# A gated delta-rule layer: the causal term of the decay exponents moves into unused rows of the log-decay product, and the stages get a new order

## The chip, the cores and the metric

One core of a Trainium2 chip runs the whole program. The metric is device time in microseconds (us) of one execution; lower is better. The engines are TensorE (PE), VectorE (DVE), ScalarE (ACT), GpSimd (POOL) and SyncE (SP), which only issues transfers here.

## The reference, cut to what matters

The input x has 4 sequences of 512 positions and 256 features. After a layer norm, it goes through an attention branch `s` and a feed-forward branch `g`, and the output is `x + s * g`. The attention branch is a gated delta rule with 16 query heads over 4 key/value heads of size 128:

```
qkv = silu(causal_conv4(x @ qkv_w.T));  q, k normalized
alpha = exp(log_sigmoid(x @ gk_w.T) / 16);  beta = sigmoid(x @ b_w.T)
step:  S = S * alpha;  delta = (v - k @ S) * beta;  S = S + outer(k, delta);  o = q @ S
s = (rms_norm(o) * out_norm_w * silu(x @ g_w.T)) @ o_w.T
```

The kernel does not step through positions. It takes chunks of 128 positions, in which the steps become matrix products with a decay matrix: for a key position s and a query position t of one chunk and head, that matrix is exp(G[t] - G[s] + log beta[s]) where s <= t, and 0 where s > t. G is the running sum of log alpha. The change is about how the exponent is put together, before the exp.

## The kernel before, in words

An iteration n is one sequence and one group of 4 heads that share a key and a value: NI = 16 iterations, each over NC = 4 chunks c. The work of an iteration is cut into named stages, and `ORDER` (lines 76 to 90) gives for each of the four engines the order of its stages in one *body*; the program runs 17 bodies and a short one ahead. Each engine works through its own list strictly in that order, and the engines meet through counters (`wait`, line 66). In body k the stages that begin with L or R work on iteration k (Ra3, Rb3, Rc3 and their like with index 3 on k - 1), FN, FS, OT and OUT on k - 1, and all the others on k + 1.

The stages that matter here:

- P0 to P5 (line 437) project k, v and the four q heads into a PSUM bank; ACT copies them out (651, 652), DVE adds three convolution taps Ca, Cb, Cc (798), ACT takes a tanh (H, 664) and DVE finishes the silu (816). G0 to G3 are the four gates.
- SK (472, 738, 826, 1059) is the norm of k. GR, GT are the Gram matrix of the keys (447, 455, 683, 833), TK, TV transposes of k and v (468).
- E0 to E3 (`exponent`, 489) build the exponent of one chunk for 4 heads, 128 x 512 numbers, on PE; ACT takes the exp (700).
- BB0 to BB3 (849) multiply both on DVE into the blocks BP. SP stores the 32 x 32 diagonal blocks of BP to DRAM (1096) and reads them back in another layout (`blkB`, 1101).
- IV0 to IV2 (1038) invert the blocks on POOL in 31 dependent steps of two instructions. SP stores the result (1106) and places it into U with 8 transfers (1116). Lt (860) on DVE waits for those and transposes; Lc, Ld, Le, Lf merge the blocks into the whole inverse.
- QR1 to QR3: PE spreads a row of G over the partitions (496), ACT takes its exp into the single buffer `gr` (702), POOL multiplies it into the queries (1031). QK0 to QK3 are the query-key products (500, 842).
- Ra, Rb, Rc, Rd (559 to 606) are the recurrence over chunks; Rk (1074) scales the keys for it on POOL. OT and OUT (506, 514) write the output.

PSUM: stages that need a bank for a moment share 3 banks in turn (`ring`, 109). A stage waits until the reader of the stage three uses earlier in PE's order has finished (`wait_bank`, 399). So the order of PE also sets who waits for whose bank.

The exponent in the kernel before takes two bf16 matmuls into one bank, each 128 x 512. The first (493) multiplies an identity `idb` with a causal matrix `cau` (0 or -1e30), repeated for 4 heads. The second (494) adds `HX` times `GX`, which have 128 rows of which only 15 hold something: rows 0 to 2 of GX hold G in three bf16 parts against ones in HX, rows 3 to 14 of HX hold log beta - G in three parts for each of 4 heads against a head indicator in GX. Two transfers per iteration (`row_parts`, 388) load these rows from DRAM; ACT issues them at QR3, in the middle of its list before, ahead of G3.

Of the kernel before, what the change touches and what calls it, by code (L numbers as in the profile page):

```python
# [24 lines left out]
P = 128  # L25
# [49 lines left out]

ORDER = dict(
    pe="""
        Ra3 P0 P1 Rb3 P2 Rc3 SK E0 E1 TV GR Lc0 E2 E3 GT TK Ld0 P3 Le0 OT0 P4 Lf0 Lc1 OT1 Rb0 OUT0
        Ld1 Rd0 P5 Rc0 OT2 OUT1 Ra1 OT3 OUT2 Rb1 G0 Le1 G1 SQ0 Rc1 QK0 SQ1 SQ2 Rd1 SQ3 Lf1 QR1 Ra2
        QK1 OUT3 Rb2 QK2 QK3 Rd2 QR2 Rc2 G2 QR3 G3""".split(),  # L80
    act="""
        P0 P1 H0 Rb3 SK P2 H1 Rc3 E0 E1 Ro3 TV GS E2 Lc0 E3 TK FS0 P3 Le0 FS1 H2 Lf0 P4 Lc1 Rb0 FS2
        H3 FS3 P5 Rc0 Ro0 H4 H5 Rb1 SQ0 G0 SQ1 G1 SQ2 Le1 SQ3 Rc1 Lf1 Ro1 QR1 Rb2 Rc2 QR2 G2 Ro2 QR3
        G3""".split(),
    dve="""
        Ra3 Ca0 Cb0 Cc0 Ca1 H0 Cb1 Cc1 Ca2 SK H1 Lt Rs3 FN Cb2 GT Ld0 BB0 BB1 BB2 BB3 Cc2 OT0 Ca3 H2
        Cb3 Cc3 OT1 OUT0 Ca4 Ld1 Cb4 H3 Cc4 Rd0 Ca5 OT2 OUT1 Cb5 Ra1 H4 Cc5 OT3 OUT2 H5 G0 G1 Rs0
        QK0 Rd1 SQ3 Ra2 OUT3 QK1 QK2 Rs1 QK3 Rd2 G2 Rs2 G3""".split(),
    pool="""
        Rk0 Rk1 SK FN Rk2 IV0 IV1 IV2 QR1 QR2 QR3""".split())  # L90
# [78 lines left out]
def attention_kernel(nc, x, wa, cw, bgk, wo, onw, w1t, w2t, w3t, cst, rows, diag, tri_d, out):  # L169
    ctx = ExitStack()  # L170
    with ctx:
# [7 lines left out]
        xnT = sb("xnT", [P, KD, NB * SEQ])  # L179
        acc = sb("acc", [P, NB * NC * D])  # L180
        cs = sb("cs", [P, C_ALL])
        cau = sb("cau", [P, P], BF16)
        idb = sb("idb", [P, P], BF16)
        one3 = sb("one3", [P, P], BF16)
        HX = sb("HX", [P, NC, P], BF16)
        GX = sb("GX", [P, NC, HG * P], BF16)
        eG, eGC, wK = sb("eG", [P, NI * 16]), sb("eGC", [P, NI * 16]), sb("wK", [P, NI * 16])
        wv = sb("wv", [P, 1])
# [61 lines left out]
        with nc.Block() as block:  # L250
# [18 lines left out]
            @block.gpsimd  # L269
            def _(pool):  # L270
                for t in (T32, X32, X64, HX, GX):
                    pool.memset(t[:], 0.0).then_inc(s_init, 1)
                pool.memset(acc[:, :], 0.0).then_inc(s_init, 1)
                pool.memset(T64[:, :], 0.0).then_inc(s_init, 1)
                for t in U:
                    pool.memset(t[:, :], 0.0).then_inc(s_init, 1)
                pool.memset(nhalf[:, :], -0.5).then_inc(s_init, 1)
                pool.wait_ge(s_c, 32)
                pool.wait_ge(s_init, 10)
                for c in range(NC):  # L280
                    pool.tensor_copy(GX[:, c, :], c0[:, C_IND - C_ALL:C_IND - C_ALL + 512]).then_inc(s_init, 1)
                    pool.tensor_copy(HX[:, c, :], c0[:, C_THREE - C_ALL:C_THREE - C_ALL + P]).then_inc(s_init, 1)
                pool.tensor_copy(cau[:, :], c0[:, C_CAU - C_ALL:C_CAU - C_ALL + P]).then_inc(s_init, 1)
                pool.tensor_copy(one3[:, :], c0[:, C_THREE - C_ALL:C_THREE - C_ALL + P]).then_inc(s_init, 1)
                pool.tensor_copy(idb[:, :], ident).then_inc(s_init, 1)

            @block.vector
            def _(dve):
# [81 lines left out]
            ks=3, rr=3, y=4, ye=4, o=4, oe=4, su=3, s=3, kh=3, o2=4, sr=4, fx=1, nf=1, fs=4, otp=4, ot=4,  # L370
            outp=4, acc=4).items()}
        C["outp"].start = 1
        for name, per in dict(wkv=1, wq=1, wg=1, cl=1, wol=1, rowl=2, dgw=4, dgr=1, eye=1, tuw=1, ur=8).items():
            C[name] = Count(sem(name + "_dma"), per, 16)

        def weights(eng, n, name, lo, hi):
# [57 lines left out]
        with nc.Block() as block:  # L434
            @block.tensor
            def _(pe):
# [842 lines left out]
```

## Time and profile before

| | |
|---|---|
| median of 3 runs | 1266.62 us (1265.91 to 1267.82) |
| the profiled execution's own time | 1269.09 us |
| its span, first to last instruction | 1267.3 us |
| busy share PE / DVE / ACT / POOL | 93% / 63% / 49% / 51% |
| mean granted TensorE clock | 0.968 of full speed |
| mean DMA rate | 52 GB/s |

The span is divided into a preparation without iterations (to about 40 us), the bodies, and the rest of the feed-forward branch (from about 1150 us). Busy times of matmuls overlap, because they are pipelined; the distance from the start of one stage to the start of the next tells more than the busy time of one. A bracket at the end of a timeline row says how long the engine stood idle ahead of it and what ended that. A row with x8 stands for eight instructions of one kind in a row, and its second column is then the time of all of them.

### The profile page before, as it was taken

To read this page: it belongs to the slowest core of one execution; us is meant where nothing else is said; L and a number is where in the kernel's file an instruction comes from. 1 tells how busy PE (TensorE), PEld (TensorE's weight loads), DVE (VectorE), ACT (ScalarE), POOL (GpSimd) and SP (SyncE) were. 2 spreads that over 40 slices of the span, in tenths; PEclk is the share of its full clock that TensorE was granted. 3 is DMA by queue.
4 is the path that set the end of the run, shared out by engine and by line. 5 is a ranking of instruction groups with operands and counts; after the bars stand their busy time and mean duration, and the time that the engine had idled before them with its cause. 6 is when DMAs were issued, how large, how long until landed. Compare 5 with 4: busy or idle time off the path is not lost. (4 is left out here: it accounts for less than half of the span.)

```text
span 1267.3 us, 21457 instructions
## 1 busy us (share of the span) xinstructions
PE 1175.6 (93%) x7202; PEld 833.4 (66%) x7202; DVE 800.8 (63%) x1622; ACT 615.0 (49%) x1269; POOL 648.2 (51%) x1233
## 2 busy tenths in 40 slices
PE   3775899999999999999999999999999999888998
PEld 3533667676767676767676776767676767675665
DVE  5453667585858584949495858585867676464333
ACT  1333456464646474747373737473737464422111
POOL 5045455656565647473838383838383747351400
PEclk9687899999999999999999999999999999899999
DMA  3011212222222212112121212121212121300111
GB/s 120 32 51 42 51 43 51 59 52 60 52 59 51 59 51 60 51 52 59 49 62 33 66 41 66 43 68 40 71 35 60 51 47 43 99 18 2 36 49 46
DMA packets 98136, 66.00 MB, mean 52 GB/s; under 512 B 75568, under 2 KB 83056, under 8 KB 98032
## 3 DMA queue, kind: packets, MB, share of 16 engines
q1 hardware_dynamic: 87583, 43.93, 13.2%
q10 hardware_dynamic: 10449, 20.74, 5.6%
q8 instruction: 57, 0.93, 0.3%
q14 instruction: 47, 0.39, 0.1%
HBM read 53.77 MB, written 10.88 MB: 51 GB/s over the span
## 5 line engine op out<-in xcount | busy, mean ns | idle before, releaser
L443 PE MATMUL bank<-xnT,wt 128*128 128x512 f32 x640 | 310.7, 614 | 29.5 <-ACT gr L706 21.5
L798 DVE SCALAR_TENSOR_TENSOR taps<-taps,cwt 128x511 f32<-128x511 f32 (+2 forms) x288 | 225.4, 788 | 29.5 <-ACT taps L652 26.6
L1050 POOL TENSOR_TENSOR blkt<-blkU,blkB 128x126 f32<-128x126 f32 (+22 forms) x496 | 201.2, 406 | 55.8 <-DMA blkB<-diag 18.2
L1053 POOL TENSOR_TENSOR blkU<-blkU,blkt 128x126 f32<-128x126 f32 (+22 forms) x496 | 205.1, 414 | 38.8
L443 PEld LDWEIGHTS bank<-xnT,wt 128*128 128x128 f32 x640 | 114.4, 194 | 142.5 <-issue 96.0
L1079 POOL TENSOR_TENSOR Kh<-Kn,wk 128x512 f32<-128x512 f32 x48 | 49.3, 1041 | 189.3 <-PE bank L604 189.3
L519 PE MATMUL bank<-wot,OT 128*128 128x256 f32 x512 | 122.1, 382 | 0.0
L821 DVE SCALAR_TENSOR_TENSOR SG<-th,bank 128x512 f32<-128x512 f32 x64 | 44.0, 688 | 114.1 <-ACT th L674 114.1
L519 PEld LDWEIGHTS bank<-wot,OT 128*128 128x128 f32 x512 | 94.8, 192 | 18.1 <-issue 7.5
L1059 POOL TENSOR_TENSOR rk<-kx,nhalf 128x4 f32<-128x4 f32 x16 | 22.6, 1414 | 148.5 <-DVE kx L826 148.5
L651 ACT COPY taps<-bank 128x512 f32<-128x512 f32 x96 | 55.6, 580 | 83.7 <-DVE QT L816 43.5
L757 ACT ACTIVATE OB<-OB,fo 128x128 f32<-128x128 f32 x256 | 81.3, 390 | 23.9 <-POOL fo L1072 23.5
L594 PE MATMUL bank<-RY,PT 128*128 128x128 f32 x512 | 92.1, 277 | 0.0
L664 ACT ACTIVATE th<-taps 128x512 f32<-128x512 f32 x96 | 59.8, 623 | 62.9 <-DVE taps L798 62.9
L592 PE MATMUL bank<-S,QT 128*128 128x128 f32 x384 | 78.1, 286 | 7.0 <-ACT RY L728 6.7
L594 PEld LDWEIGHTS bank<-RY,PT 128*128 128x128 f32 x512 | 76.0, 194 | 7.2 <-issue 7.2
L1072 POOL TENSOR_TENSOR fo<-fx,nhalf 128x16 f32<-128x16 f32 x16 | 52.5, 3284 | 53.5 <-DVE fx L920 53.5
L1036 POOL TENSOR_TENSOR QT<-QT,gr 128x512 f32<-128x512 f32 x48 | 61.1, 1273 | 25.6 <-ACT gr L706 25.6
L890 DVE SCALAR_TENSOR_TENSOR RY<-bank,sR,Vn 128x128 f32<-128x128 f32 x192 | 53.8, 343 | 31.6 <-PE bank L569 31.6
L485 PEld LDWEIGHTS bank<-cs,sqr 128*128 128x128 f32 x512 | 63.6, 192 | 15.3 <-issue 15.3
L906 DVE SCALAR_TENSOR_TENSOR S<-S,dec,bank 128x128 f32<-128x128 f32 x128 | 35.9, 343 | 59.3 <-PE bank L604 31.4
L592 PEld LDWEIGHTS bank<-S,QT 128*128 128x128 f32 x384 | 60.2, 194 | 19.6 <-ACT RY L728 18.9
(190 smaller groups left out, 2302.2 us busy)
## 6 DMA issues: line engine op xcount, KB each, us to landing
wt<-in_wa ACTq DMA_DIRECT2D x31, 512.0 KB, 3.7
wot<-in_wo SPq DMA_DIRECT2D x16, 512.0 KB, 3.6
blkB<-diag SPq DMA_DIRECT2D x16, 512.0 KB, 4.0
diag<-BP SPq DMA_DIRECT2D x64, 64.0 KB, 2.0
blkU<-in_cst SPq DMA_DIRECT2D x16, 256.0 KB, 2.9
tri_d<-blkU SPq DMA_DIRECT2D x16, 256.0 KB, 2.0
U<-tri_d SPq DMA_DIRECT2D x128, 32.0 KB, 2.8
wt<-in_wa ACTq DMA_DIRECT2D x15, 256.0 KB, 2.6
```

The source lines that it names most:

```text
L443: mm = pe.matmul(bank(name)[:, :], wt[:, t if t < 6 else t - 4, kk, :], xnT[:, kk, bass.ds((n // NG) * SEQ, SEQ)], start=(kk == 0), stop=( ...
L485: mm = pe.matmul(bank("SQ0")[:, 4 * c + h:4 * c + h + 1], sqr[c % 2][:, h * P:(h + 1) * P], cs[:, C_ONES:C_ONES + 1], start=True, stop=True)
L519: mm = pe.matmul(bank(f"OUT{c}")[:, 0:D], OT[c % 2][:, h * P:(h + 1) * P], wot[:, h, :], start=(h == 0), stop=(h == HG - 1))
L592: pe.matmul(bO[:, h * P:(h + 1) * P], heads(QT[p], c)[:, h, :], S[:, h * P:(h + 1) * P], start=True, stop=False)
L594: mm = pe.matmul(bO[:, h * P:(h + 1) * P], heads(PT[p], c)[:, h, :], RY[:, h * P:(h + 1) * P], start=(c == 0), stop=True)
L651: act.copy(xr[t % 2][:, :], bank(f"P{t}")[:, :])
L664: act.activation(th[t % 2][:, :], cacc[t % 2][:, :], ACT.Tanh, scale=0.5).then_inc(C["th"].sem, 1)
L757: last = act.activation(o, o, ACT.Identity, scale=fo[:, 4 * c + h:4 * c + h + 1])
L798: dve.scalar_tensor_tensor(a[:, d:SEQ], b[:, 0:SEQ - d], cwt[:, t, 3 - d:4 - d], a[:, d:SEQ], ALU.mult, ALU.add).then_inc(C["conv"].sem, 1)
L1036: pool.tensor_tensor(q, q, gr[:, :], ALU.mult).then_inc(C["qt"].sem, 1)
L1050: pool.tensor_tensor(t, col, row, ALU.mult).then_inc(sub.sem, 1)
L1053: pool.tensor_tensor(u, u, t, ALU.subtract).then_inc(sub.sem, 1)
```

## The change

E0 to E3 no longer use `cau` and `idb`, and both tiles are gone. Each chunk now has two versions of the stationary matrix, HX[:, c, 0] and HX[:, c, 1], for the positions 0 to 63 and 64 to 127 of the queries. GX gets a pattern in its rows 64 to 127 that was zero: row 64 + r is 1 where the query position modulo 64 is r. The same rows of HX hold 0 or -1e30 (r against the key position), so that one product gives the decay terms and the causal term at once. Two matmuls of 256 columns each (every head's first or second 64 positions) replace two of 512. The 12 rows of HX that change from iteration to iteration are now loaded twice, so `row_parts` issues three transfers where it issued two. `ORDER` is a new list for all four engines.

```
-        Ra3 P0 P1 Rb3 P2 Rc3 SK E0 E1 TV GR Lc0 E2 E3 GT TK Ld0 P3 Le0 OT0 P4 Lf0 Lc1 OT1 Rb0 OUT0
-        Ld1 Rd0 P5 Rc0 OT2 OUT1 Ra1 OT3 OUT2 Rb1 G0 Le1 G1 SQ0 Rc1 QK0 SQ1 SQ2 Rd1 SQ3 Lf1 QR1 Ra2
-        QK1 OUT3 Rb2 QK2 QK3 Rd2 QR2 Rc2 G2 QR3 G3""".split(),
+        P0 Ra3 P1 Rb3 P2 Rc3 SK Lc0 TK E0 Ld0 E1 E2 GR Le0 TV P3 GT Lf0 Lc1 E3 P4 Rb0 OT0 P5 Rd0 Ld1
+        Rc0 OT1 OUT0 Le1 Ra1 OT2 OUT1 Rb1 QR1 Lf1 Rc1 OT3 G0 Rd1 OUT2 G1 G2 SQ0 Ra2 SQ1 SQ2 OUT3 SQ3
+        G3 Rb2 QK0 QK1 Rc2 QK2 QR2 QK3 QR3 Rd2""".split(),
     act="""
-        P0 P1 H0 Rb3 SK P2 H1 Rc3 E0 E1 Ro3 TV GS E2 Lc0 E3 TK FS0 P3 Le0 FS1 H2 Lf0 P4 Lc1 Rb0 FS2
-        H3 FS3 P5 Rc0 Ro0 H4 H5 Rb1 SQ0 G0 SQ1 G1 SQ2 Le1 SQ3 Rc1 Lf1 Ro1 QR1 Rb2 Rc2 QR2 G2 Ro2 QR3
-        G3""".split(),
+        P0 P1 Rb3 H0 SK P2 Rc3 Lc0 TK E0 H1 Ro3 E1 E2 GS Le0 P3 TV Lf0 E3 FS0 Rb0 H2 Lc1 FS1 P4 H3
+        FS2 Rc0 P5 Le1 FS3 Rb1 H4 QR1 H5 G0 SQ0 SQ1 Rc1 G1 G2 Lf1 SQ2 Ro0 SQ3 Ro1 G3 Rb2 Rc2 Ro2 QR2
+        QR3""".split(),
     dve="""
-        Ra3 Ca0 Cb0 Cc0 Ca1 H0 Cb1 Cc1 Ca2 SK H1 Lt Rs3 FN Cb2 GT Ld0 BB0 BB1 BB2 BB3 Cc2 OT0 Ca3 H2
-        Cb3 Cc3 OT1 OUT0 Ca4 Ld1 Cb4 H3 Cc4 Rd0 Ca5 OT2 OUT1 Cb5 Ra1 H4 Cc5 OT3 OUT2 H5 G0 G1 Rs0
-        QK0 Rd1 SQ3 Ra2 OUT3 QK1 QK2 Rs1 QK3 Rd2 G2 Rs2 G3""".split(),
+        Ra3 Ca0 Cb0 Cc0 Ca1 H0 Lt Cb1 Cc1 SK Ld0 H1 Rs3 Ca2 Cb2 FN Cc2 GT BB0 BB1 BB2 BB3 Ca3 OT0 H2
+        Cb3 Cc3 Ld1 Rd0 H3 OT1 Ca4 Cb4 Ra1 OUT0 OT2 Cc4 OUT1 Ca5 H4 Cb5 Cc5 H5 OT3 G0 Rd1 OUT2 G1
+        Rs0 Ra2 G2 OUT3 SQ3 Rs1 QK0 G3 QK1 QK2 QK3 Rd2 Rs2""".split(),
     pool="""
-        Rk0 Rk1 SK FN Rk2 IV0 IV1 IV2 QR1 QR2 QR3""".split())
+        Rk0 SK Rk1 FN Rk2 IV0 IV1 IV2 QR1 QR2 QR3""".split())
...
-        HX = sb("HX", [P, NC, P], BF16)
+        HX = sb("HX", [P, NC, 2, P], BF16)
...
-            eng.dma_start(HX[3:15], rows[256 + 16 * n:272 + 16 * n].rearrange("(c h) a t -> (h a) c t", h=HG)
-                          ).then_inc(C["rowl"].sem, 16)
+            for u in range(2):
+                eng.dma_start(HX[3:15, :, u, :], rows[256 + 16 * n:272 + 16 * n].rearrange("(c h) a t -> (h a) c t", h=HG)
+                              ).then_inc(C["rowl"].sem, 16)
...
-                    wait(pe, C["rowl"], n, 2)
+                    wait(pe, C["rowl"], n, 3)
                     wait_bank(pe, f"E{c}", n)
-                    b = bank(f"E{c}")
-                    pe.matmul(b[:, :], idb[:, :], cau[:, :].unsqueeze(1).to_broadcast([P, HG, P]), start=True, stop=False)
-                    pe.matmul(b[:, :], HX[:, c, :], GX[:, c, :], start=False, stop=True).then_inc(C["ep"].sem, 1)
+                    def late(a):
+                        return a.rearrange("p (h u t) -> p u h t", h=HG, u=2)
+                    for u in range(2):
+                        mm = pe.matmul(late(bank(f"E{c}")[:, :])[:, u], HX[:, c, u, :], late(GX[:, c, :])[:, u], start=True, stop=True)
+                    mm.then_inc(C["ep"].sem, 1)
...
+    r = p - 64
+    c[:, C_HXA:C_HXA + P] = np.where(p < 64, p < 3, np.where((t >= 64) | (t > r), -1e30, 0.0))
+    c[:, C_HXB:C_HXB + P] = np.where(p < 64, p < 3, np.where((t >= 64) & (t - 64 > r), -1e30, 0.0))
...
+    turn = np.arange(HG * P)[None, :] % 64
+    c[:, C_IND:C_IND + HG * P] = np.where(p < 64, (p >= 3) & (p < 15) & ((p - 3) // 3 == head), turn == r)
```

The rest of the diff sets up these constants on POOL ahead of the bodies: HX is filled from 256 columns where it was 128, and the two copies into `cau` and `idb` are gone. The names and lines of all other stages stay.

## Rows read from the trace of the kernel before

**Rows 1.** Windows view, one period: us, then busy us (instructions) per engine, clock, DMA.
```profile
255.00:320.00 65.00, 63.68 (x415) 45.77 (x415) 45.07 (x91) 36.51 (x77) 37.60 (x74) 1.00 0.21 55
```

**Rows 2.** Timeline of POOL: start us, us; QR1 of the first and last iteration.
```profile
105.49 1.26 POOL L1036 TENSOR_TENSOR QT<-QT,gr 128x512 f32<-128x512 f32 x1
...
1081.75 1.27 POOL L1036 TENSOR_TENSOR QT<-QT,gr 128x512 f32<-128x512 f32 x1
```

**Rows 3.** Timeline of POOL in one period, around the inversion.
```profile
625.81 1.28 POOL L1036 TENSOR_TENSOR QT<-QT,gr 128x512 f32<-128x512 f32 x1
...
629.94 1.27 POOL L1036 TENSOR_TENSOR QT<-QT,gr 128x512 f32<-128x512 f32 x1 [0.79 <-ACT gr L706]
...
659.55 1.04 POOL L1079 TENSOR_TENSOR Kh<-Kn,wk 128x512 f32<-128x512 f32 x1 [11.53 <-PE bank L604]
660.54 0.68 POOL L1050 TENSOR_TENSOR blkt<-blkU,blkB 128x31 f32<-128x31 f32 x1
```

**Rows 4.** Timeline of VectorE, same period: end of the blocks, and a slow tap.
```profile
645.18 1.12 DVE L833 SCALAR_TENSOR_TENSOR gr<-bank,rk,cs 128x128 f32<-128x128 f32 x4
...
650.42 0.41 DVE L858 TENSOR_TENSOR BP<-PT,gr 128x256 f32<-128x256 f32 x1
...
659.65 1.48 DVE L798 SCALAR_TENSOR_TENSOR taps<-taps,cwt 128x510 f32<-128x510 f32 x1
```

**Rows 5.** Timeline of SP's transfers, same period; then landing times of blkB and U.
```profile
627.91 5.14 SPq L1116 DMA_DIRECT2D U<-tri_d  x8
650.86 1.96 SPq L1096 DMA_DIRECT2D diag<-BP  x4
...
656.02 0.57 SPq L1101 DMA_DIRECT2D blkB<-diag  x1
...
DMA to landing us min/median/max: 3.8/4.0/4.2
...
DMA to landing us min/median/max: 2.0/2.8/4.4
```

**Rows 6.** Timeline of TensorE, same period, from G3 to the end of GT.
```profile
627.85 1.98 PE L443 MATMUL bank<-xnT,wt 128*128 128x512 f32 x4 [0.79 <-ACT gr L706]
629.67 1.02 PE L569 MATMUL bank<-S,KT 128*128 128x512 f32 x2
630.53 3.60 PE L443 MATMUL bank<-xnT,wt 128*128 128x512 f32 x8
...
637.21 0.49 PE L592 MATMUL bank<-S,QT 128*128 128x128 f32 x2 [0.45 <-ACT RY L728]
637.53 0.39 PE L594 MATMUL bank<-RY,PT 128*128 128x128 f32 x2
637.75 0.39 PE L592 MATMUL bank<-S,QT 128*128 128x128 f32 x2
...
640.12 0.38 PE L494 MATMUL bank<-GX,HX 128*128 128x512 bf16 x1
640.34 0.38 PE L493 MATMUL bank<-cau,idb 128*128 128x512 bf16 x1
...
642.40 1.15 PE L533 MATMUL bank<-T,BP 128*64 128x64 f32 x16
643.48 0.39 PE L493 MATMUL bank<-cau,idb 128*128 128x512 bf16 x1
...
644.86 0.63 PE L468 MATMUL bank<-cs,KT 128*128 128x128 f32 x4
```

**Rows 7.** Timeline of ScalarE, same period: the last QR exp, its transfers, P0.
```profile
629.26 0.60 ACT L706 ACTIVATE gr<-bank 128x512 f32<-128x512 f32 x1 [0.46 <-POOL QT L1036]
...
629.65 0.32 ACTq L393 DMA_DIRECT2D HX<-rows  x1
...
632.49 0.59 ACT L651 COPY taps<-bank 128x512 f32<-128x512 f32 x1 [1.82 <-PE bank L443]
632.97 0.69 ACT L652 ACTIVATE taps<-bank,cwt 128x512 f32<-128x512 f32 x1
```

More of the change, by code:

```diff
@@ L44 @@
 C_ALL = 384
-C_CAU, C_IND, C_THREE, C_TRI = C_ALL, C_ALL + P, C_ALL + P + HG * P, C_ALL + (2 + HG) * P
+C_HXA, C_HXB, C_IND, C_THREE, C_TRI = C_ALL, C_ALL + P, C_ALL + 2 * P, C_ALL + (2 + HG) * P, C_ALL + (3 + HG) * P
 C_END = C_TRI + P
@@ L181, in attention_kernel @@
         cs = sb("cs", [P, C_ALL])
-        cau = sb("cau", [P, P], BF16)
-        idb = sb("idb", [P, P], BF16)
         one3 = sb("one3", [P, P], BF16)
-        HX = sb("HX", [P, NC, P], BF16)
+        HX = sb("HX", [P, NC, 2, P], BF16)
         GX = sb("GX", [P, NC, HG * P], BF16)
@@ L281, in _ @@
                     pool.tensor_copy(GX[:, c, :], c0[:, C_IND - C_ALL:C_IND - C_ALL + 512]).then_inc(s_init, 1)
-                    pool.tensor_copy(HX[:, c, :], c0[:, C_THREE - C_ALL:C_THREE - C_ALL + P]).then_inc(s_init, 1)
-                pool.tensor_copy(cau[:, :], c0[:, C_CAU - C_ALL:C_CAU - C_ALL + P]).then_inc(s_init, 1)
+                    pool.tensor_copy(HX[:, c], c0[:, C_HXA - C_ALL:C_HXA - C_ALL + 2 * P].rearrange("p (u t) -> p u t", u=2)
+                                     ).then_inc(s_init, 1)
                 pool.tensor_copy(one3[:, :], c0[:, C_THREE - C_ALL:C_THREE - C_ALL + P]).then_inc(s_init, 1)
-                pool.tensor_copy(idb[:, :], ident).then_inc(s_init, 1)
             @block.vector
@@ L372, in attention_kernel @@
         C["outp"].start = 1
-        for name, per in dict(wkv=1, wq=1, wg=1, cl=1, wol=1, rowl=2, dgw=4, dgr=1, eye=1, tuw=1, ur=8).items():
+        for name, per in dict(wkv=1, wq=1, wg=1, cl=1, wol=1, rowl=3, dgw=4, dgr=1, eye=1, tuw=1, ur=8).items():
             C[name] = Count(sem(name + "_dma"), per, 16)
@@ L1236, in constants @@
     c[:, C_STR:C_STR + P] = p < t
-    c[:, C_CAU:C_CAU + P] = np.where(p <= t, 0.0, -1e30)
+    r = p - 64
+    c[:, C_HXA:C_HXA + P] = np.where(p < 64, p < 3, np.where((t >= 64) | (t > r), -1e30, 0.0))
+    c[:, C_HXB:C_HXB + P] = np.where(p < 64, p < 3, np.where((t >= 64) & (t - 64 > r), -1e30, 0.0))
     head = np.arange(HG * P)[None, :] // P
-    c[:, C_IND:C_IND + HG * P] = (p >= 3) & (p < 15) & ((p - 3) // 3 == head)
+    turn = np.arange(HG * P)[None, :] % 64
+    c[:, C_IND:C_IND + HG * P] = np.where(p < 64, (p >= 3) & (p < 15) & ((p - 3) // 3 == head), turn == r)
     c[:, C_THREE:C_THREE + P] = p < 3
```

## The prediction

> **What bounds the kernel now.** The chain of waits is no help here: its pieces all lie behind 1170 us, in the feed-forward rest. So I read the windows first, to see whether one engine is full. Over one period of 65 us TensorE is busy 63.68 us, at full clock [rows 1]. That looks like a kernel bound by TensorE, but 1.24 us of idle time stand in that period (0.79 ahead of G3, 0.45 ahead of Rc3 [rows 6]), so something else holds it up a little in every iteration. The second view is the timeline of POOL. The inversion ends where QR1's product starts: 105.49 us in the first iteration and 1081.75 in the last [rows 2], fifteen periods of 65.08 us. What lies between two such ends is a loop through all engines, and its legs add up to the period [rows 3 to 6]:
>
> - from the end of one inversion (625.81) to G3 on TensorE (627.85), which waits for the exp of QR2 to free its bank: 2.04 us;
> - G3 to the end of GT, that is the start of TK at 644.86: 17.01 us of TensorE's own list;
> - GT's scaling on DVE (645.18), Ld0's copies, BB0 to BB3, done at 650.83: 5.97 us;
> - to the inversion's start at 660.54: 9.71 us. SP's block store is issued at 650.86, `blkB` at 656.02, and lands 4.0 us later at 660.02; the key scaling Rk2 ends at about the same time;
> - the inversion, to 690.81 (625.81 plus a period): 30.27 us.
>
> The sum is 65.00. So the period is a loop: inversion, QR, projections, Gram matrix, blocks, DRAM, inversion. TensorE is full because the second leg, and nearly all its other work, lies inside it. A change gains only what shortens this loop, and only until TensorE's own list is longer.
>
> **The change part by part.** *The halved exponent.* A matmul of 512 bf16 columns takes 0.22 us from start to start (640.12 to 640.34 [rows 6]). Each E stage is two of these now; two of 256 columns would be 0.217. No row has 256 bf16 columns. The nearest is an f32 matmul of 128 columns, which streams in two instructions: L592 and L594 alternate every 0.22 us with two instructions each (637.53, 637.75 [rows 6]), 0.11 us per instruction, weights exchanged each time. I take 0.11, hence 0.217 us less per chunk; the other end is no saving at all, if output in runs of 64 columns cost the full pitch. Per iteration TensorE has 4 x 0.217 = 0.87 us less, over 16 iterations 13.9 us. The Trainium skill's page "TensorE: Matmul & The Clock Gate", section "Back-to-back issue gap", speaks against this: it gives sustained spacings of 131 ns at 512 columns and 81 ns at 128, so fewer columns save less than their share. The trace does not agree at 512 columns (0.22 us).
>
> *The order, as the loop sees it.* The first leg now ends at P1: in the new list of banks P1 takes the one that QR3 held (P0 takes QK3's). QR3's exp starts 3.45 us after the inversion and takes 0.60 [rows 3, 7], so P1 can start 4.10 us after it, where G3 started after 2.04. That is 2.06 us later, but much less is left on TensorE up to GT. Against the second leg of before: G3 and P0 leave and P3 enters, one projection less, -1.82; Ra3 lies ahead of P1, -0.86; four E of 0.434 become three of 0.217 (E3 moves behind GT), -1.09; the wait ahead of Rc3 and its surroundings, -0.55 (P2's 1.81 from 634.85 ends at 636.66, Rc3 starts at 637.21); about 0.15 between E1 and TV, where no idle time is printed; TK enters, +0.50; Ld0 and Le0 enter, 1.08 each as Lc0 (642.40 to 643.48), +2.16 [rows 6]. Two new waits: Ld0 follows Lc0 with only TK and E0 (0.70 us) between them, while ACT needs 0.2 us of delay and two copies of 0.39 for it, +0.33; Le0 waits for DVE's three copies of Ld0 (1.34 us) behind E1, E2 and GR, +0.20. That makes 15.73 us. The third leg loses Ld0's copies, which now lie before GT: 0.2 delay, GT's 1.12, eight block products of 0.34, together 4.1 us. The fourth leg no longer ends with Rk2, because Rd0 moves from behind P4 and Ld1 to right behind P5 and comes 3 us ahead of `blkB`: 660.02 - 650.83 = 9.2 us. The inversion stays at 30.27. Sum: 4.10 + 15.73 + 4.1 + 9.2 + 30.27 = 63.4 us.
>
> *TensorE's own list.* 65.00 less 1.24 of printed idle and 0.87 of E is 62.9; with the two new waits 63.4. So both limits lie together, and neither gives more than 1.6 us per period.
>
> *ACT's and DVE's path beside it.* P0 goes ahead of Ra3, but ACT copies it behind QR3, and QR3's transfers are now three. They are issued while the exp runs, the second in 0.32 us [rows 7], so the third holds ACT until 1.0 us after the exp started; then P0's copy and scaling (1.17 us from 632.49 to the end of 633.66 [rows 7]), three taps, tanh, silu, square. That lands about 0.38 us before SK is due on TensorE. POOL's Rk0 (1.04 us) follows QR3's product, which ends 5.4 us after the inversion, and so lies beside the first tap. In the trace a tap beside such a product took 1.48 us in place of 0.74 [rows 3, 4]. Of these 0.74 us 0.38 are covered, 0.35 reach the loop. The lower bound of this price is 0, if they miss each other; the upper is the whole Kh, 1.04. The Trainium skill's page "SBUF — State Buffer", section "SBUF: two separate sides", calls the shared port an exclusive lock under which the loser blocks for the whole instruction; by that the tap could lose all of 1.04, the period would be 0.3 longer than by the row. I take 0.35: period 63.75.
>
> *The third transfer itself* lands far ahead of E0, which comes more than 8 us behind P1. It costs nothing but its issue.
>
> *Lt*, moved up on DVE ahead of Cb1, Cc1, SK and Ld0, waits for U. The eight transfers are issued from 2.1 to 7.2 us after the inversion, the last starting at 6.6, and land after 2.0 to 4.4 [rows 5]: 8.6 to 11.0. The new order wants Lt at 4.10 + 5.15 = 9.25 and can bear 0.44 more. At the median, 2.8, it is 9.4: free. At the worst it costs 1.3.
>
> *Ends.* Ahead of the loop: GT waits behind P3, but TensorE stood still there for VT anyway; I count 0. Behind the last inversion Ra3 no longer stands behind G3 (1.82 us at 627.85 [rows 6]): -2.
>
> **Sum.** 15 x (65.00 - 63.75) = 18.8, and 2: 20.8 us off. The profiled execution had 1269.09 us, so that would be 1248.3; it lay 2.5 us above the median of the runs, 1266.62. From the median: 1246 us.
>
> **The rivals.**
> 1. *The short matmuls cost as much as the long ones* (runs of 64 columns, or a floor under the spacing). For it: no row of 256 columns. Against: the 0.11 us spacing above. Then the three E in the second leg take 0.65 more and TensorE's list 0.87: 64.3 to 64.6 with the tap; I take 64.5. 15 x 0.5 + 2 = 9.5: 1257 us.
> 2. *ACT becomes the first leg's end*, and nothing is gained. P0's copy stands behind three issues and three waits on POOL's products; if the issues take 0.5 us each, and the lock catches two taps instead of one, the path to SK is 0.6 + 0.74 longer, and the loop 65.0. For it: both engines are in order, 0.38 us of slack. Against: the issues shown took 0.3. 1265 us.
> 3. *Slower: Lt blocks DVE.* Place: Lt, behind which SK's small step, Ld0 and H1 queue, for which TensorE waits in E1, Le0 and TV. Price: every us that U lands later than 9.7 us after the inversion goes into the period. It decides from 10.95, where the loop is 65.0 again. Weights for the next k and v are issued at P1, in the midst of U's transfers; 2.6 us behind them makes 12.0, a period of 66.05, 15 x 1.05 = 16, less 2: 1281 us. For it: the worst U took 4.4 us. Against: in the period shown weights are also issued among U's transfers, and DVE does not wait for U there.
>
> **How the numbers follow.** Forecast 0.70, rival 1 0.10, rival 2 0.09, rival 3 0.09, the rest 0.02. The forecast's own range runs from 1238 (period 63.4 with no lock and 4 us at the end) to 1256 (period 64.4). A measurement of this kernel can tell 0.2%, 2.5 us, from no change. Faster: forecast and rival 1, and a part of rival 2, 0.82; same, most of rival 2, 0.08; slower, rival 3 and the rest, 0.10. The range takes the forecast and rival 1 and leaves out rivals 2 and 3: 1236 to 1260.
>
> **What would show it.** E0 to E2 with instructions 0.11 us apart; the inversion's ends 63.4 to 64.1 us apart; P1, not G3, waiting for an exp of `gr`, about 4.1 us after the inversion's end; short waits at Ld0 and Le0; the inversion starting 9.2 us after the last block product, on `blkB`; one tap of 1.2 to 1.5 us beside Rk0. Wrong it would be if DVE waited at Lt for U, if SK on TensorE waited for the square of k by more than a us, or if the inversion's ends stayed 65 us apart.

## The result, and the profile after

The changed kernel takes 1235.97 us (median of 4 runs, 1229.84 to 1242.47) against 1266.26 us (1264.05 to 1267.82) for the kernel before on the same chip: ratio 0.9761, 95% interval 0.9734 to 0.9789, 30.3 us less. The forecast was 1246, and the time lies just below the low end of its range, 1236. The profiled execution, 1229.84 us, was the fastest of the four.

| profiled execution | before | after |
|---|---|---|
| span, us | 1267.3 | 1228.0 |
| up to the first QR1 product | 105.49 | 106.53 |
| fifteen periods, QR1 to QR1 | 976.26 | 944.17 |
| from the last QR1 to the end | 185.55 | 177.30 |

So 32.1 of the 39.3 us of these two executions come out of the periods (65.08 to 62.94 us in the mean; the forecast had 18.8 us there), 8.25 out of the end (forecast 2), and the start lost 1.0. The rows of after that answer to [rows 1]: windows view of one period (us, then busy us of each engine, clock, DMA).

```profile
255.00:320.00 65.00, 64.93 (x428) 47.94 (x428) 47.60 (x97) 38.01 (x81) 37.72 (x74) 1.00 0.20 55
```

By this view TensorE is idle 0.07 us, where [rows 1] leave 1.32 (65.00 less 63.68; 1.24 of it was printed as waits). The view of what TensorE waited for between 400 and 900 us (us in total, times, longest) has two lines for eight periods:

```profile
PE bank L466 <- DVE VT L816: 0.4, 1, 0.4
PE bank L533 <- DVE T L866: 0.2, 1, 0.2
```

In the period shown nothing but TensorE's own list sets the pace. It is not so in all of them. Of the thirteen steady periods of this execution (from 190 us on, each from the first gram transpose, a matmul of GT, to the next) five take 62.27 to 62.29 us, and four have a stretch of lower TensorE clock and take 63.95 to 63.97. The other four take 62.67 to 63.00 at full clock: in these `blkB` is issued 4.8 us or more behind `diag`, or lands 4.0 us or more after its issue (3.8 in the five), the inversion ends late, and TensorE waits at SK or behind it, in one of them 0.37 us for V. There the loop sets the pace. POOL's timeline, against [rows 2, 3]: QR1 of the first, of two middle and of the last iteration, and between the middle ones QR3's product, Rk2 and the first step of an inversion.

```profile
106.53 1.26 POOL L1036 TENSOR_TENSOR QT<-QT,gr 128x512 f32<-128x512 f32 x1
...
294.53 1.28 POOL L1036 TENSOR_TENSOR QT<-QT,gr 128x512 f32<-128x512 f32 x1
...
298.66 1.27 POOL L1036 TENSOR_TENSOR QT<-QT,gr 128x512 f32<-128x512 f32 x1 [0.79 <-ACT gr L706]
...
323.21 1.04 POOL L1079 TENSOR_TENSOR Kh<-Kn,wk 128x512 f32<-128x512 f32 x1 [5.45 <-PE bank L604]
326.68 0.24 POOL L1050 TENSOR_TENSOR blkt<-blkU,blkB 128x31 f32<-128x31 f32 x1 [2.42 <-DMA blkB<-diag]
...
356.83 1.26 POOL L1036 TENSOR_TENSOR QT<-QT,gr 128x512 f32<-128x512 f32 x1
...
1050.70 1.26 POOL L1036 TENSOR_TENSOR QT<-QT,gr 128x512 f32<-128x512 f32 x1
```

As forecast, Rk2 is no longer the last: it ends at 324.25, and the inversion waits 2.42 us for `blkB`. SP's issues of that period, against [rows 5]:

```profile
319.11 1.96 SPq L1096 DMA_DIRECT2D diag<-BP  x4
321.17 0.43 SPq L1099 DMA_DIRECT2D blkU<-in_cst  x1
322.69 0.57 SPq L1101 DMA_DIRECT2D blkB<-diag  x1
```

`blkB` is issued 3.58 us behind `diag`, where [rows 5] have 5.16. TensorE's timeline from P1 to the stage behind GT, against [rows 6]:

```profile
299.55 1.88 PE L441 MATMUL bank<-xnT,wt 128*128 128x512 f32 x4
...
308.11 0.38 PE L493 MATMUL bank<-GX,HX 128*128 128x256 bf16 x2
308.54 1.14 PE L541 MATMUL bank<-U,X 128*64 128x64 f32 x16
309.61 0.61 PE L493 MATMUL bank<-GX,HX 128*128 128x256 bf16 x4
310.06 1.06 PE L450 MATMUL bank<-KT 128*128 128x128 f32 x8
...
314.98 1.15 PE L555 MATMUL bank<-U,X 128*64 128x64 f32 x16
```

E1 and E2 together take 0.45 us (309.61 to 310.06), 0.11 for each product of 256 columns. E0 alone takes 0.43 (308.11 to 308.54); from E0 to Ld0 it is 0.53 with the old exponent in the same order (the run *order alone* below), so of the 0.22 us that E0 saves only 0.10 comes through; Ld0 isn't ready earlier. VectorE, against [rows 4] (four taps, the scaling of GT, the last block product), and ScalarE, against [rows 7] (QR3's exp, the two new transfers, P0's copy):

```profile
300.80 2.97 DVE L798 SCALAR_TENSOR_TENSOR taps<-taps,cwt 128x511 f32<-128x511 f32 x4
...
315.09 1.13 DVE L833 SCALAR_TENSOR_TENSOR gr<-bank,rk,cs 128x128 f32<-128x128 f32 x4
...
318.66 0.42 DVE L858 TENSOR_TENSOR BP<-PT,gr 128x256 f32<-128x256 f32 x1
```

```profile
297.99 0.60 ACT L706 ACTIVATE gr<-bank 128x512 f32<-128x512 f32 x1 [1.47 <-POOL QT L1036]
...
298.37 0.85 ACTq L391 DMA_DIRECT2D HX<-rows  x2
299.33 0.59 ACT L651 COPY taps<-bank 128x512 f32<-128x512 f32 x1 [0.75 <-PE bank L441]
```

The legs of the loop in this period, as the prediction named them:

| leg | forecast | measured |
|---|---|---|
| inversion's end to P1 | 4.10 | 5.02 (294.53 to 299.55; the exp ended at 298.59, P1 comes when TensorE gets to it) |
| P1 to the end of GT | 15.73 | 15.43 (to 314.98) |
| to the last block product | 4.1 | 4.10 (to 319.08) |
| to the inversion | 9.2 | 7.60 (to 326.68) |
| the inversion | 30.27 | 30.15 (to 356.83) |

### The profile page after: what moved, and what is told of

Same layout as the page of the kernel before. It is cut to its first block and busy times, and to the rows that moved or that the text cites. A ratio compares the mean times of both kernels' runs of the same rounds, so it can differ in the third digit from the quotient of the medians.

```text
span 1228.0 us, 21471 instructions
## 1 busy us (share of the span) xinstructions
PE 1153.3 (94%) x7202; PEld 839.4 (68%) x7202; DVE 804.8 (66%) x1622; ACT 610.5 (50%) x1269; POOL 642.9 (52%) x1231
## 5 line engine op out<-in xcount | busy, mean ns | idle before, releaser
L1050 POOL TENSOR_TENSOR blkt<-blkU,blkB 128x126 f32<-128x126 f32 (+22 forms) x496 | 195.3, 394 | 95.8 <-DMA blkB<-diag 58.2
L798 DVE SCALAR_TENSOR_TENSOR taps<-taps,cwt 128x511 f32<-128x511 f32 (+2 forms) x288 | 217.9, 761 | 21.7 <-ACT taps L652 17.1
L1053 POOL TENSOR_TENSOR blkU<-blkU,blkt 128x126 f32<-128x126 f32 (+22 forms) x496 | 209.8, 423 | 38.9
L519 PE MATMUL bank<-wot,OT 128*128 128x256 f32 x512 | 128.0, 395 | 0.0
L674 ACT ACTIVATE th<-bank 128x512 f32<-128x512 f32 x64 | 38.2, 597 | 145.5 <-PE bank L441 145.5
L1059 POOL TENSOR_TENSOR rk<-kx,nhalf 128x4 f32<-128x4 f32 x16 | 16.3, 1018 | 166.7 <-DVE kx L826 166.7
L846 DVE SCALAR_TENSOR_TENSOR PT<-bank,rk,PT 128x512 f32<-128x512 f32 x64 | 48.0, 750 | 77.5 <-PE bank L503 77.5
L483 PEld LDWEIGHTS bank<-cs,sqr 128*128 128x128 f32 x512 | 66.1, 196 | 15.9 <-issue 14.8
L1036 POOL TENSOR_TENSOR QT<-QT,gr 128x512 f32<-128x512 f32 x48 | 60.9, 1270 | 27.3 <-ACT gr L706 27.3
L912 DVE TENSOR_REDUCE so<-o 128x4 f32<-128x512 f32 x64 | 43.4, 679 | 42.2 <-ACT o L751 42.1
```

The source lines that it names most:

```text
L483: mm = pe.matmul(bank("SQ0")[:, 4 * c + h:4 * c + h + 1], sqr[c % 2][:, h * P:(h + 1) * P], cs[:, C_ONES:C_ONES + 1], start=True, stop=True)
L519: mm = pe.matmul(bank(f"OUT{c}")[:, 0:D], OT[c % 2][:, h * P:(h + 1) * P], wot[:, h, :], start=(h == 0), stop=(h == HG - 1))
L798: dve.scalar_tensor_tensor(a[:, d:SEQ], b[:, 0:SEQ - d], cwt[:, t, 3 - d:4 - d], a[:, d:SEQ], ALU.mult, ALU.add).then_inc(C["conv"].sem, 1)
L1036: pool.tensor_tensor(q, q, gr[:, :], ALU.mult).then_inc(C["qt"].sem, 1)
L1050: pool.tensor_tensor(t, col, row, ALU.mult).then_inc(sub.sem, 1)
L1053: pool.tensor_tensor(u, u, t, ALU.subtract).then_inc(sub.sem, 1)
```

## The experiments

A period below is the distance between the first gram transposes (the matmuls of GT) of successive iterations on TensorE; "typical" is the value that repeats where TensorE's clock stays at 2.4 GHz. Many executions have stretches of 3.41 us (or twice that) at 1.2 GHz, and a period with one is up to 1.7 us longer. Stretches are counted from 190 us to the last such transposes, in the profiled execution. The kernel before ran beside each group of them: 1267.37, 1266.28, 1264.76 and 1266.32 us.

| kernel | median, us (lowest to highest) | ratio to before, 95% | typical period | stretches |
|---|---|---|---|---|
| before | 1266 | | 64.98 | 2 |
| after | 1235.97 (1229.84 to 1242.47) | 0.9761 (0.9734 to 0.9789) | 62.28 | 4 |
| after, again | 1234.41 (1234.01 to 1235.94) | 0.9761 (0.9737 to 0.9785) | 62.64 to 62.68 (one of 62.29) | 4 |
| order alone | 1238.92 (1233.75 to 1243.58) | 0.9778 (0.9745 to 0.9812) | 62.90 | 5 |
| exponent alone | 1266.19 (1263.13 to 1269.67) | 1.0002 (0.9982 to 1.0021) | 64.73 | 2 |
| old order, Rd0 early | 1265.23 (1261.15 to 1269.84) | 0.9990 (0.9969 to 1.0010) | 64.05 | 5 |
| the two above together | 1264.56 (1260.04 to 1266.13) | 0.9983 (0.9967 to 0.9998) | 63.85 | 5 |
| after, Rd0 late | 1267.67 (1262.65 to 1272.87) | 1.0018 (1.0000 to 1.0035) | 65.06 | 2 |
| after, squares bf16 | 1228.43 (1227.79 to 1232.86) | 0.9702 (0.9672 to 0.9732) | 61.64 to 62.1 | 0 |
| after, squares apart | 1237.33 (1231.92 to 1237.62) | 0.9775 (0.9745 to 0.9804) | 62.90 | 0 |
| after, two rows | 1232.10 (1225.15 to 1237.44) | 0.9734 (0.9671 to 0.9797) | 62.28 to 62.43 | 3 |
| squares bf16, two rows | 1218.12 (1216.38 to 1219.28) | 0.9620 (0.9575 to 0.9664) | 60.9 to 61.3 | 1 |
| squares bf16, ring turned | 1258.87 (1255.15 to 1262.16) | 0.9954 (0.9937 to 0.9971) | 62.35 | 10 |
| the same, Lc0 to Le0 late | 1316.66 (1313.56 to 1320.39) | 1.0410 (1.0367 to 1.0452) | 68.0 (nearly all with a stretch) | 17 |

**After, again.** No edit.

> The changed kernel as it is, timed once more. Theory A (TensorE's own list sets the period, so every stretch at 1.2 GHz is paid in full): the times again differ by several us from execution to execution, and they order by the mean granted clock, about 0.15 to 0.2 us for each 0.0001 of it, round 1236 us; the executions of the kernel before, whose TensorE has room, stay within 4 us. Theory B (the spread has nothing to do with the clock): no order by the clock. Theory C (the spread was chance of the first four): all within 4 us.

All within 2 us, and no order by the clock: 1234.01 at 0.968, 1234.41 at 0.964, 1235.94 at 0.969. Theory C has it; the first four runs do order by the clock, but that does not repeat. In this run's profiled execution the loop sets the pace in eight of the nine periods without a stretch.

**The order alone.** The exponent of before in the changed kernel, with its two transfers instead of three (the lines are shortened):

```
-  for u in range(2):
-      mm = pe.matmul(late(bank(f"E{c}")[:, :])[:, u], HX[:, c, u, :], late(GX[:, c, :])[:, u], start=True, stop=True)
+  pe.matmul(b[:, :], idb[:, :], cau[...].to_broadcast([P, HG, P]), start=True, stop=False)
+  pe.matmul(b[:, :], HX[:, c, :], GX[:, c, :], start=False, stop=True)
```

> The new order of the stages with the old exponent (two matmuls of 512 columns for each chunk, one load of HX). Theory A (TensorE's list of 62.2 us sets the new period): each of the four exponents costs 0.22 us more on TensorE, 0.87 us a period, nothing hides it: 63.1 us a period, 13 us more than the changed kernel, about 1249 us, and TensorE still without idle time in a steady period. Theory B (the forecast's loop over inversion and exponent sets the period): three of the four exponents lie in the loop, 0.65 us a period, about 1246 us, and TensorE waits somewhere in each period. Theory C (the exponent was beside the point, the order alone gave the gain): about 1236 us.

The windows view of one period of it:

```profile
438.08:500.99 62.91, 62.51 (x413) 46.36 (x415) 45.05 (x90) 36.27 (x78) 37.46 (x73) 1.00 0.21 56
```

62.90 us against 62.28: where TensorE's list sets the pace, the exponent is worth 0.62 us a period, not 0.87 (against the periods of 62.67 it is 0.2). About 0.11 is given back at Ld0, as said above, 0.10 at TV, which waits for V, and 0.02 at Le0. In the medians that is 3 to 4.5 us, within the spread of the runs. Neither A's 13 nor C's 0 us, nor B, in which TensorE would wait in each period; the order gives nearly all of the gain: 64.98 to 62.90 us, the pauses of TensorE of before. Which of the moves in the new order gives how much was not tried, except for Rd0's place below.

**The exponent alone.** The changed kernel with the four lists of `ORDER` as they were.

> The old order of the stages with the new exponent. Theory A (the old period was the chain inversion, exp on ScalarE, TensorE's list from G3 to Rd0, third transfer of Rk2, inversion; all four exponents lie in that list): 0.87 us less a period, 64.1 us, 13 us in all, about 1253 us. Theory B (the forecast's loop, through the gram product, the diagonal blocks and their transfer): all four exponents come ahead of the gram transposes there too, so the same 13 us, unless the blocks' transfer sets the start of the inversion, which then starts on it and not on Rk2. Theory C (saved TensorE time is given back at the next wait): 1266 us.

Theory C, nearly: 0.25 us a period. What TensorE waited for between 400 and 900 us (in the kernel before: 5.5 for the exp, none for V):

```profile
PE bank L441 <- ACT gr L706: 7.7, 8, 1.0
PE bank L466 <- DVE VT L816: 2.9, 7, 0.4
```

What TensorE saves ahead of TV and G3 it largely waits there: in eight periods 2.2 us more at G3 and 2.9 more at TV, 0.6 a period of the 0.87. My theory of the old loop was incomplete: by these waits it has links through QR2's exp and through VectorE (V's convolution) that a shorter TensorE list doesn't move.

**The old order, Rd0 early.**

```
-        Ld1 Rd0 P5
+        Rd0 Ld1 P5
```

> The kernel before with one stage moved: TensorE does Rd0 ahead of Ld1 and not behind it, 1.08 us earlier. Theory A (in the kernel before the inversion starts on Rk2, which waits for Rd0, and the transfer of the diagonal blocks lands up to 2 us earlier except in some 5 of 16 periods, where it is held up): the inversion starts 1.08 us earlier in about 10 periods and some 0.5 us earlier in the others, 64.1 us a period, 13 us less, about 1253 us (1250 to 1256). Theory B (the forecast's: transfer and Rk2 end at about the same time in every period, so the transfer takes over): at most 0.5 us a period, 1259 us or more. Theory C (the chain is elsewhere): 1266 us.

The period goes as A says, 64.98 to 64.05, and POOL's timeline shows the inversion still right behind Rk2:

```profile
724.20 1.04 POOL L1079 TENSOR_TENSOR Kh<-Kn,wk 128x512 f32<-128x512 f32 x1 [10.26 <-PE bank L604]
725.20 0.24 POOL L1050 TENSOR_TENSOR blkt<-blkU,blkB 128x31 f32<-128x31 f32 x1
```

The time follows by 1 to 2 us at most, where fifteen such periods would give 14. Five stretches at 1.2 GHz where the kernel before has two, which make their periods 1.4 to 3.2 us longer. The mean period of the last twelve is 64.80 against 65.07.

**Both of these together**, Rd0 early and the new exponent in the old order:

> The old order with Rd0 ahead of Ld1 and with the new exponent, so that of the new order only Rd0's place is there. Theory A (the old order has further waits of TensorE, for V's convolution, for RY, for X32, some 1.2 us, and saved exponents are partly given back there): 63.5 us an undisturbed period, 62.3 in the changed kernel; half-clock stretches as in the old order with Rd0 early; 1255 to 1260 us. Theory B (the two edits add up in full): 63.2 us, 1240 us. Theory C (neither is worth anything in the old order): 1266 us.

63.85, near A; 1264.56. So in the old order 1.13 us a period are to be had, and hardly any of it reaches the median; the mean granted clock of these runs is 0.954 to 0.966, of before's 0.968 to 0.975.

**After, Rd0 late.**

```
-  P5 Rd0 Ld1 Rc0 OT1 OUT0 Le1 Ra1
+  P5 Ld1 Rc0 OT1 OUT0 Rd0 Le1 Ra1
```

> The changed kernel with TensorE's Rd0 4.2 us later (behind OUT0, not ahead of Ld1), so that Rk2 ends 1.4 us behind the landing of the diagonal blocks, which now starts the inversion. Theory A (TensorE's list sets the undisturbed period of 62.3 us, and the loop over the inversion runs beside it with 0.8 us to spare): 0.6 us more a period, 62.9, with a wait of TensorE in each, some 9 us in all, 1243 to 1246 us. Theory B (the forecast's loop with its 9.2 us leg sets the period): the full 1.4 us a period, 21 us, about 1256 us. Theory C (the loop has room to spare): 1235 us.

2.8 us a period, more than any theory had. POOL's timeline:

```profile
330.65 1.04 POOL L1079 TENSOR_TENSOR Kh<-Kn,wk 128x512 f32<-128x512 f32 x1 [10.09 <-PE bank L604]
331.65 0.69 POOL L1050 TENSOR_TENSOR blkt<-blkU,blkB 128x31 f32<-128x31 f32 x1
```

The period shown takes 64.67 us: from the first gram transpose (317.25) to the inversion 14.40, where the changed kernel has 12.12 to 12.23 in most of its periods (314.45 to 326.68 in the one shown above); the inversion 30.80 (to 362.45), where it has 30.15 to 30.26, which I can't explain; and 19.47 from there to the next gram transpose. The typical periods of 65.06 have the same first two legs and 19.85 in the third, since TensorE also waits 0.4 to 0.5 us for V at TV. With 19.85 the changed kernel's own legs are 12.13 + 30.25 + 19.85 = 62.23, against its list of 62.28. So the loop of the changed kernel has 0.05 us to spare beside TensorE's list, not 0.8, and 0.45 where V isn't late. Loop and list are a tie.

**Squares as bfloat16.**

```
-  pe.matmul(bank("SQ0")[...], sqr[c % 2][:, h * P:(h + 1) * P], cs[:, C_ONES:C_ONES + 1], ...)
+  pe.matmul(bank("SQ0")[...], sq16[c % 2][:, h * P:(h + 1) * P], one1[:, 0:1], ...)
...
```

(SK and the activations that write the squares change in the same way.)

> The changed kernel with the squares of K and Q kept as bfloat16, so that each of the 20 one-column products of a period is one pass and not two. Theory A (TensorE's list sets the period down to the loop): 20 x 0.11 = 2.2 us off the list, of which the loop (61.5 us, less 0.4 for the K sums in it) lets 1.2 through: 61.1 us a period, TensorE waits about 1 us in each, 15 to 18 us less, 1217 to 1221 us. The half-clock stretches, which in all kernels so far begin right behind these one-column products, become rarer. Theory B (something else than TensorE sets 62.3): 1235 us.

A, at a third to a half of its size: 6 to 7.5 us less than the changed kernel. TensorE now waits; the largest of its waits between 194 and 900 us:

```profile
PE bank L444 <- ACT gr L709: 11.1, 11, 1.7
PE bank L444 <- DVE SG L824: 7.7, 11, 0.7
```

1.0 us in each period is P1 waiting for QR3's exp, the wait that the forecast named. Lc0 waits too, 0.55 us a period in the mean, for Lt's result T. Periods in which `blkB` lands late take 62.9 us and more against 61.64; a full TensorE no longer covers the delay, of which the changed kernel's periods of 62.84 and 63.00 show about half. The stretches at 1.2 GHz in the steady part are gone.

**Squares apart.**

```
-  G1 G2 SQ0 Ra2 SQ1 SQ2 OUT3 SQ3 G3
+  G1 SQ0 G2 SQ1 Ra2 SQ2 OUT3 SQ3 G3
```

> The changed kernel with the four groups of one-column products of Q apart (a wide product between any two of them); the same work. Theory A (the half-clock stretches of the steady part, 3 to 5 in an execution at one place of the period, right behind two adjacent groups, come of these groups standing together): no such stretch at that place, no periods of 64 us, 4 x 1.7 us less, about 1228 us, unless Ra2, now 0.9 us later, costs as much. Theory B (the stretches come of something else): as many of them, 1235 us.

A for the stretches (none from 190 to 1100 us), but the period is 62.90: G3 now waits for SQ0's bank, among others.

```profile
PE bank L441 <- DVE eq L839: 2.1, 8, 0.3
```

That is 0.27 of the 0.62 us a period. 15 x 0.6 us replace 4 x 1.7 us of half clock.

**Two rows**, in the changed kernel and in the one with bfloat16 squares: the exp of QR2 gets a second tile (the edit is shortened; POOL's product reads that tile, and SK's square waits until it has):

```
-  wait(act, C["qt"], n, c - 1)
-  act.activation(gr[:, :], bank(f"QR{c}")[:, :], ACT.Exp)
+  wait(act, C["sqp"], n, 4) if c == 2 else wait(act, C["qt"], n, c - 2)
+  act.activation((sqr[1] if c == 2 else gr)[:, :], bank(f"QR{c}")[:, :], ACT.Exp)
```

> The changed kernel with a second tile for the decay rows (the second row's exponential goes into a tile of squares that is free by then), so that the second exponential is done ahead of the end of the inversion and the third waits for the first product only: the bank that P1 takes is free 2 us earlier. Theory A (TensorE's list of 62.3 us sets the undisturbed period, the loop through P1 is a few tenths below it): undisturbed periods as before, 62.3, the in-between ones of 62.7 to 63.0 gone, 3 us less at most, 1231 to 1236 us. Theory B (the forecast's: the loop sets it): 0.5 us or more less a period, 1227 us or less.

> The kernel with squares in bfloat16 and the same second tile for the decay rows. Theory A (there the loop sets the period, and P1's wait for the third exponential is one of two links, Lc0's wait for the transposed inverse the other): P1's wait goes, Lc0's grows by what it can't give, 61.2 to 61.5 us an undisturbed period, about 1222 us. Theory B (P1 is the only link): TensorE's list, 60.1 us, 1207 us. Theory C (the landing of the diagonal blocks alone sets it): 1228 us.

In the changed kernel the typical period stays at 62.28 to 62.43, though P1's link is 2 us looser: theory A, P1's link is not what binds. Periods of 62.89 to 63.04 remain too, those in which `blkB` comes late. With bfloat16 squares the same edit takes 10 us off, to 1218.12. TensorE's waits between 190 and 1000 us there:

```profile
PE bank L536 <- DVE T L873: 15.1, 13, 2.0
PE bank L444 <- DVE SG L828: 9.1, 13, 0.7
```

P1's wait is gone, and Lc0's for T, Lt's result, is 1.2 us a period; VectorE itself waits at Lt 0.94 us a period for U. Theory A again, both links are as said. This is the fastest version.

**The ring turned** (P1 takes a bank of QK3; QR2 ahead of QK2), then also Lc0, Ld0, Le0 later:

```
-    return uses + [None] * (-len(uses) % BANKS)
+    at = [u[0] for u in uses].index("P2") + 1
+    return uses[:at] + [None] * (-len(uses) % BANKS) + uses[at:]
-    QK2 QR2 QK3 QR3 Rd2
+    QR2 QK2 QK3 QR3 Rd2
```

> The kernel with squares in bfloat16, and TensorE's ring of banks turned so that P1 takes a bank that the products QK3 free and no longer the one of the third decay row, whose exponential ended 0.1 us before P1 in it (QR2 goes ahead of QK2 on TensorE for that). Theory A (in that kernel the loop over the inversion sets the period, and P1's wait for the exponential is one of two links, the other being the loaded inverse, its transposes on VectorE and Lc0, where TensorE waits 0.4 us): the wait of P1 goes, that of Lc0 grows, 61.2 to 61.4 us an undisturbed period, about 1222 us. Theory B (P1's bank is the only link): TensorE's list, 60.1 us, 1205 us. Theory C (no link): 1228 us.

> As the kernel with the ring turned, and Lc0, Ld0 and Le0 one or two stages later on TensorE, ScalarE and VectorE, so that both links have 1 us of room. Theory A (then TensorE's list binds, 62.3 less the 2.2 us of the squares): 60.1 to 60.5 us an undisturbed period, 1207 to 1212 us. Theory B (a third link is close behind, the transfer of the diagonal blocks): above 61 us, with TensorE waiting, 1220 us or more.

Both fall. With QR2 three places ahead of QR3, QR3 takes QR2's bank and waits for its exp:

```profile
301.96 0.39 PE L502 MATMUL bank<-GX,one 128*128 128x512 bf16 x1 [2.38 <-ACT gr L710]
```

I had cured one link and made a worse one, and a stretch at 1.2 GHz begins 0.8 us behind this wait (302.74); ten periods have one and take 64.0 to 65.3 us. Those without one take 62.35, so most of the 30 us lost are the stretches, and only a smaller part is the wait itself. In the second kernel two E stages also wait 1.9 us each for banks of SK and TV. They tell nothing of the theories beyond that a turn of the ring can put waits of 2 us on TensorE.

## Why the prediction was wrong

- **"660.02 - 650.83 = 9.2 us" is the step that failed.** I read it in one period, and that was a slow one. One period earlier the kernel before issues `blkB` 3.59 us behind `diag`, not 5.16:

```profile
585.87 1.96 SPq L1096 DMA_DIRECT2D diag<-BP  x4
587.93 0.43 SPq L1099 DMA_DIRECT2D blkU<-in_cst  x1
589.46 0.57 SPq L1101 DMA_DIRECT2D blkB<-diag  x1
```

  In 12 of before's 16 iterations it is 3.5 to 4.2, in four 4.9 to 5.2. With 3.59 the leg is 7.6, as measured after, and the loop 63.4 - 1.6 = 61.8, or 62.15 with the forecast's 0.35 for the lock. The path was right: `blkB` does start the inversion, and its store, load and landing are the leg; the term was 1.6 us too long. The wrong value went unnoticed because "Rk2 ends at about the same time": in the kernel before Rk2, not `blkB`, started every steady inversion, and Rd0 one stage earlier moves it at once (64.05).
- **"TensorE's own list ... 63.4" failed too**; measured 62.28. With the leg alone put right the forecast would still have been 63.4, so it took both. The list with the old exponent is 62.90 (order alone), 2.10 us under 65.00, of which the forecast took off only the printed 1.24. Most of the other 0.86 stood in the trace before: from the start of one row to the start of the next, pauses are longer than the printed idle. G3 starts 1.16 us behind QR3's product, which takes 0.22 where nothing waits, so 0.94 for a printed 0.78:

```profile
691.67 0.38 PE L498 MATMUL bank<-GX,one 128*128 128x512 bf16 x1
692.83 1.98 PE L443 MATMUL bank<-xnT,wt 128*128 128x512 f32 x4 [0.78 <-ACT gr L706]
```

  Rc3 loses 0.64 for a printed 0.45 in the same way [rows 6], and TV 0.15 with nothing printed: 1.73 of the 2.10. The forecast had seen two of these in its second leg (0.55 and 0.15) and left them out of the list. The exponent then takes 0.62 instead of 0.87; of the forecast's two new waits Ld0's is 0.21 (forecast 0.33), of which 0.10 was there with the old exponent too, and Le0's 0.02 (0.20); TV waits 0.10 longer than with the old exponent, which was not forecast. 0.87 less 0.11, 0.02 and 0.10 is 0.64, against 0.62 measured.
- **Which limit binds.** The forecast had the loop at 63.4 to 63.75 and the list equal to it. The tie is real, only 1.2 us lower: list 62.28, loop 62.23 in the quick periods and longer whenever `blkB` comes late. Looser P1 alone: no change; shorter list alone: 0.6 of 2.2 us; both: 1.0 to 1.4.
- **The lock, 0.35,** is hidden by the list in the changed kernel, and shows about that size where the loop sets the pace. In the period shown above four taps take 2.97 us, 0.74 each: Rk0 ends at 300.93, and the first tap begins only at 300.80. In three of twelve periods they meet for longer, and the first tap takes 0.92 to 1.00. With Rd0 late they meet in ten of twelve; in the period behind the inversion shown there (the first tap begins at 368.45, Rk0 ends at 368.83, and the four take 3.16; rows of ScalarE, TensorE, POOL and VectorE):

```profile
366.27 0.84 ACTq L391 DMA_DIRECT2D HX<-rows  x2
366.54 1.98 PE L441 MATMUL bank<-xnT,wt 128*128 128x512 f32 x4 [0.21 <-ACT gr L706]
367.24 0.58 ACT L651 COPY taps<-bank 128x512 f32<-128x512 f32 x1 [0.75 <-issue]
367.80 1.03 POOL L1079 TENSOR_TENSOR Kh<-Kn,wk 128x512 f32<-128x512 f32 x1
368.45 3.16 DVE L798 SCALAR_TENSOR_TENSOR taps<-taps,cwt 128x511 f32<-128x511 f32 x4 [0.95 <-ACT taps L652]
373.05 1.05 PE L474 MATMUL bank<-cs,sqr 128*128 128x1 f32 x8
```

  There P1 waits for QR3's exp, as forecast, 4.09 us behind the inversion's end, and SK (373.05) starts 6.51 us behind P1, where TensorE's own list takes 6.11 (299.55 to 305.66 in the changed kernel): 0.4 us in the loop, by the third transfer's issue and the tap together, forecast 0.35. The Trainium skill's page "SBUF — State Buffer", section "SBUF: two separate sides", says that the engine that comes second to the shared port is blocked for the whole instruction of the first; the traces agree nearly: a tap that meets a GpSimd product ends 0.54 to 0.55 us behind that product's end, of its own 0.74, in before [rows 3, 4] as here.
- **Right:** 0.11 us for 256 columns (rival 1 falls: three of four exponents keep it). The Trainium skill's page "TensorE: Matmul & The Clock Gate", section "Back-to-back issue gap", gives 131 ns at 512 columns and 81 ns at 128; the runs have 0.22 us at 512 and 0.11 at 256, and decide. QR3's exp ends 4.06 us after the inversion (forecast 4.10). Rival 2 falls by its price: P0's copy does start 0.1 us behind the end of the third transfer's issue in eight of twelve periods (299.33 and 299.22 in the one shown), in three of them with P0's product done 0.9 us or more before, but that and the tap come to 0.4 us, not to the 1.3 that it needs. Rival 3 falls too: VectorE waits at Lt for U in two steady periods only, 0.50 and 0.33 us, where the rival needs 1.05 in each. The third leg is 4.10. Of the signs, P1 did not wait for an exp in the changed kernel (it does, 1.0 us a period, with bfloat16 squares), and the inversion's ends came closer than 63.4 us.
- **The end, 8.25 instead of 2.** Part is shown: in the kernel before five stretches at 1.2 GHz lie behind 1085 us, in the profiled execution after one. How much the shorter path gives beside that was not separated.

The sum with measured terms: 15 x (65.08 - 62.94) = 32.1, plus 8.25, less 1.04 at the start, is 39.3 us between the two profiled executions; the medians differ by 30.3, since the other runs after are 5 to 13 us slower than the profiled one, and the profiled one before lay 2.5 us above its median.

## What to carry to other kernels

Read a leg of a loop in several iterations before it becomes a term: a transfer's time in one iteration may be an outlier that the present bound hides. When a loop and the fullest engine's list come out equal, neither edit alone pays in full: take from both, as here (bfloat16 squares 6 to 8 us and two rows 2 to 4 us by themselves, 16 to 18 together). A ring of banks closes loops of its own: a stage that only needs a bank waits for whatever frees it.

## What the runs showed of the hardware

- **A clock that drops in a full stream.** In after each stretch at 1.2 GHz of the steady part begins 32.6 to 33.3 us behind the first gram transpose, inside or at most 0.5 us behind a group of one-column products, two of which lie close together there. TensorE's timeline, and the windows view of the stretch behind it (TensorE busy 3.40 of 3.40 us, clock 0.50):

```profile
343.88 0.95 PE L483 MATMUL bank<-cs,sqr 128*128 128x1 f32 x8
344.69 1.10 PE L569 MATMUL bank<-S,KT 128*128 128x512 f32 x2
345.63 1.84 PE L483 MATMUL bank<-cs,sqr 128*128 128x1 f32 x16
347.33 3.42 PE L519 MATMUL bank<-wot,OT 128*128 128x256 f32 x8
```

```profile
347.70:351.10 3.40, 3.40 (x12) 2.78 (x10) 1.14 (x3) 0.12 (x1) 2.85 (x8) 0.50 0.00 0
```

  So do all 32 stretches in the steady parts of the nine traces with f32 squares that have any (these four among them), none of them with a printed pause of TensorE in the 4 us before. With the groups apart there is none. With bfloat16 squares, half as many passes, there is none in the plain kernel; the turned rings have 10 and 17 of them and the kernel with two rows 1, and these begin inside or up to 1 us behind a wait of 1.9 us or more. A busy engine is no proof of a full clock.
- **A late transfer.** In the slow period `diag` lands 3.7 us after its last issue, in the other 2.1; the DMA view of the slow one (652.8 to 656) has one more line:

```profile
q8 instruction: 1, 0.02, 1.8%
...
diag<-BP SPq DMA_DIRECT2D x1, 64.0 KB, 3.7
```

```profile
diag<-BP SPq DMA_DIRECT2D x1, 64.0 KB, 2.1
```

  A packet of the instruction queue is moved just then. In all fourteen traces `diag` lands late, after 3.0 to 3.9 us, in 53 of 224 iterations, and in each of the 53 a 16 KB packet of that queue starts 1.5 to 3.2 us behind the first of its four issues. The other 171 land after 2.1 us; 169 have no such packet in that time, and the packets of the other two come as the landing ends. That the packet is the cause was not tried by an edit.
